# A four-layer graph and expert network on one core: destination list first, attributes in eight parts, tokens picked digit by digit, semaphores set by all engines

## The chip, the core and the metric

The kernel runs on one NeuronCore of a Trainium2 chip. The core has five engines with instruction streams of their own: PE (TensorE, matrix products), DVE (VectorE), ACT (ScalarE), POOL (GpSimd) and SP (SyncE, which issues most of the transfers). They meet only through semaphores. The metric is the device time of one execution in microseconds, the median of several runs.

## The reference, cut to what matters

3125 nodes with 256 features, 50000 edges (`src`, `dst`, sorted by `dst`, each with 64 attributes). Four layers; each adds a graph step and an expert or feed-forward step to `x`, both taken from the normalised `x`.

```python
x = x + gat_4_heads(layernorm(x), src, dst)             # sum of exp(-leaky(s)) * h[dst] over the edges of a src
x = x + top2_of_6_experts(layernorm(x))                 # router with a hidden layer, 3 products per expert
x = x + gat_2_heads(layernorm(x), src, dst)
x = x + top2_of_8_experts(layernorm(x))                 # 256 -> 1024 -> 256, gelu
x = x + two_gat_convs(layernorm(x), src, dst)           # softmax over the edges of a dst, plus self loops
# second half of the third layer: the N // 2 - 1 tokens with the highest score alone get the feed-forward
weights = x_n @ wr + br
_, idx = top_k(weights, k)                              # ties go to the lower index
y = gelu(x_n[sel] @ w1 + b1) @ w2 + b2
x = x + x_n + scatter(y * weights[sel])
# fourth layer: messages filtered by the edge attributes, summed over src
v = softplus(x_a @ Wi.T + bi) + segment_sum(softplus(x_a @ Wj.T + bj)[dst] * (edge_attr @ G.T), src)
for k in range(3): v = v + softplus(v @ R1[k].T + c1[k]) @ R2[k].T + c2[k]
x = x + softplus(v) @ Wv.T + bv
x = x + experts_routed_by_a_graph(layernorm(x), own_32768_edges)   # "router" edges among 2048 tokens
```

## The kernel before

Nodes lie in 25 tiles of 128 (`NT` = 25), `x` stays on the chip as `k.X`. The program is a row of some 40 stages. Each is a `with stage(...)` with buffers and semaphores of its own. At a stage's start POOL sets the semaphores to one (L80 to L82) and all engines meet in a barrier (L83); at its end they meet again (L89) and POOL clears the stage's semaphores (L92). So nothing of a stage overlaps the next.

A graph step needs the edges in lists by destination tile. `place_edges` makes such a list: DVE counts, ranks and places the edges of each of the 25 tiles, which gives every edge its row in a table in memory (`src_row`, `dst_row`, `r_row`). There are three: `os` (by `src`), `od` (by `dst`) and `or` (the router's edges). The edge arrays are 128 x 391 (`m` = 391), those of the router 128 x 256. The contents are then written to the table column by column, with one indirect DMA of 128 rows issued by POOL for each column: the class `Scatter` (L172), with records of 8 bytes (4 for `src_words`) that lie on the chip, or `StreamScatter`, which loads the 64 attributes of 16 columns at a time (L203) and scatters rows of 256 bytes (L212). Such scatters are given as `jobs` to stages where POOL has nothing else to do; the stage ends only when they have landed. `Spread` (L240 to L250) does the same for part of `src_words` on PE and DVE instead.

The order of stages, with their names in the code (the digit is dropped in the profile's tile names): `os`, `or`, `t0` (`make_table`), `e0` (`edge_pass`: 420 gathers on POOL), `f0` (`finish_attention`), `k1`, `c1`, `m1` (router, choice, experts by `feed_forward`), `t2`, `e2`, `f2`, `k3`, `c3`, `pt3` (`place_tokens`: a place in `rows3` for each token and expert), `od`, `m3` (`expert_groups`: 32 groups of 256 rows, each with two weight loads of 1 MB), `tr3`, `od_read`, twice `t4r`, `e4r`, `f4r`, then `k5`, `p5` (`pick_tokens`), `m5`, `t6` (`atom_tables`), `e6` (`edge_filter`), `r6`, `o6`, `or_read`, `t7`, `e7`, `s7`, `c7`, `k7`, `m7`.

The jobs before: `src_words` 75 columns by `Spread` in `or` and 97 in `t0`, 88 by POOL in `or` and 131 in `t0`; attributes 36, 26, 6 and 323 columns in `f0`, `k1`, `c1`, `m1`; the 391 of `od` in `m3`; the router's 38, 96 and 122 in `k5`, `p5`, `m5`. In `od` POOL sends the tokens' rows to `rows3` (`Send`, 50 indirect DMAs, L1826).

In `make_table` with a softmax (`t4r`, `t7`) POOL finds the maximum over partitions with `partition_all_reduce` when DVE has the least of each partition, and runs its jobs after that. `place_tokens` has `rows3` filled with zeros: POOL clears a buffer (L1741) and SP writes it four times. `pick_tokens` writes the scores to memory and reads them back as a row on every partition; DVE then compares all 3200 with each of its 25 columns, 74 instructions in all, to get each token's rank.

## Time and profile before

| | us |
|---|---|
| median of 3 runs (6739.81 to 6761.2) | 6748.81 |
| profiled execution | 6751.45 |
| its span | 6749.7 |
| busy PE | 5078.8 (75%) |
| busy DVE | 3910.1 (58%) |
| busy ACT | 2744.3 (41%) |
| busy POOL | 3795.7 (56%) |

The chain that ended last covers just the last stage (5% on PE) since it does not go back over a barrier, so the view of stretches is the one to read: one row per stage, with the busy time of each engine, the granted clock of PE as a share of 2.4 GHz, the share of the DMA engines and the rate. The zeros of `rows3` are 4 transfers of 2048 KB, 14.0 us each to landing; the weights of `m3` are 64 of 1024 KB, 7.8 us each.

### The profile page before, as it was taken

How to read it: one execution, taken by the hardware profiler on the slowest of the kernel's cores; microseconds unless marked ns; L12 is line 12 of the kernel's file. 1: busy time of each engine (PE TensorE's matmuls, PEld its weight loads, DVE VectorE, ACT ScalarE, POOL GpSimd, SP SyncE). 2: the span in 40 equal slices, each digit the busy share in tenths (PEclk: the TensorE clock that was granted, in tenths of full speed). 3: DMA queues.
4: the chain of work that ended last, by engine and by line, in shares of the span. 5: the costliest groups of instructions: out<-in, count | busy, mean ns of one | idle time of the engine just before them, and what ended most of it. 6: DMA issues, size and time to landing. Idle time of an engine off the chain costs nothing. (4 is left out here: it accounts for less than half of the span.)

```text
span 6749.7 us, 95169 instructions
## 1 busy us (share of the span) xinstructions
PE 5078.8 (75%) x22223; PEld 3806.2 (56%) x22223; DVE 3910.1 (58%) x14626; ACT 2744.3 (41%) x8472; POOL 3795.7 (56%) x3879
## 2 busy tenths in 40 slices
PE   2658865996887247793998688834779997899798
PEld 1346644665666146672666466623546665799576
DVE  7757763335666630014888588754367755799522
ACT  0135553222444111122787487710221124799411
POOL 3777765773776167724777277747347740577100
PEclk9878877998887578996999799957889988555699
DMA  2023331111334145652444344410034430000000
GB/s 108 20 58 105 107 81 52 59 59 57 106 105 93 67 121 140 134 156 85 106 105 104 66 106 105 101 19 14 9 93 132 131 80 5 8 8 8 18 12 19
DMA packets 330089, 500.21 MB, mean 74 GB/s; under 512 B 113630, under 2 KB 235305, under 8 KB 329001
## 3 DMA queue, kind: packets, MB, share of 16 engines
q0 software_dynamic: 161536, 325.25, 20.2%
q1 hardware_dynamic: 159320, 155.32, 8.2%
q10 hardware_dynamic: 8784, 14.76, 0.6%
q8 instruction: 147, 2.41, 0.1%
q14 instruction: 302, 2.47, 0.1%
HBM read 423.42 MB, written 71.62 MB: 73 GB/s over the span
## 5 line engine op out<-in xcount | busy, mean ns | idle before, releaser
L965 PE MATMUL e_psO<-e_ROWS,e_S 128*128 128x257 f32 (+3 forms) x4080 | 1265.6, 438 | 5.2 <-DVE e_ROWS L1047 4.2
L870 POOL DMA_INDIRECT e_ROWS<-table,src_other x840 | 821.5, 978 | 349.7 <-issue 239.8
L870 POOL DMA_INDIRECT e_ROWS<-table,dst_other x880 | 847.4, 963 | 280.9 <-issue 226.7
L965 PEld LDWEIGHTS e_psO<-e_ROWS,e_S 128*128 128x128 f32 x4080 | 826.7, 235 | 77.8 <-DVE e_ROWS L1047 7.2
L922 ACT ACTIVATE e_VAL<-e_S,e_FAR 128x128 f32<-128x128 f32 x2160 | 696.0, 390 | 233.0 <-DVE e_FAR L1124 217.2
L996 PE MATMUL e_psS<-ident,e_S 128*128 128x128 f32 x2040 | 508.1, 338 | 203.2 <-DVE e_S L1136 198.6
L2408 POOL DMA_INDIRECT e_ROWS<-table,src_other x420 | 399.8, 952 | 299.4 <-POOLq L83 171.7
L1634 PE MATMUL m_psA<-XT,m_W 128*128 x1440 | 408.4, 441 | 208.3 <-DMA m_W<-in_fw 142.1
L880 ACT ACTIVATE e_ST<-e_psS 128x256 f32<-128x256 f32 x1020 | 388.5, 381 | 402.2 <-PE e_psS L996 399.8
L1697 DVE SCALAR_TENSOR_TENSOR X<-m_psB,gates,X 128x256 f32 x275 | 133.1, 484 | 683.0 <-PE m_psB L1658 668.6
L996 PEld LDWEIGHTS e_psS<-ident,e_S 128*128 128x128 f32 x2040 | 280.6, 167 | 437.1 <-DVE e_S L1136 391.4
L980 PEld LDWEIGHTS e_psZ<-e_NB,e_ST 128*128 128x128 f32 x2400 | 393.7, 234 | 205.1 <-issue 199.0
L980 PE MATMUL e_psZ<-e_NB,e_ST 128*128 128x2 f32 (+1 forms) x2400 | 422.7, 282 | 76.3 <-DVE e_NB L1111 70.7
L1634 PEld LDWEIGHTS m_psA<-XT,m_W 128*128 128x128 f32 x1440 | 272.8, 193 | 340.1 <-issue 236.4
L172 POOL DMA_INDIRECT dst_table<-dst_rec,dst_row x391 | 374.4, 958 | 141.1 <-issue 118.6
L870 POOL DMA_INDIRECT e_ROWS<-table,r_other x320 | 357.7, 1118 | 149.1 <-issue 112.8
L1020 DVE TENSOR_TENSOR acc<-e_psO,acc 128x260 f32 (+1 forms) x840 | 357.2, 425 | 136.2 <-PE e_psO L965 74.8
L911 ACT ACTIVATE e_ROWS<-e_ROWS 128x64 f32<-128x64 f32 (+1 forms) x1260 | 369.3, 356 | 151.2 <-DVE e_ROWS L1055 144.4
L988 PE MATMUL e_psV<-ident,e_VAL 128*128 128x128 f32 x1520 | 359.7, 350 | 63.3 <-ACT e_VAL L922 56.9
L903 ACT ACTIVATE e_ROWS<-e_ROWS 128x256 f32<-128x256 f32 x880 | 399.5, 501 | 0.1
L212 POOL DMA_INDIRECT src_table<-m_job_rec,src_row x323 | 315.4, 976 | 103.2 <-issue 98.1
L1674 ACT ACTIVATE m_H<-m_psA,m_B 128x640 f32<-128x640 f32 x180 | 143.0, 794 | 509.1 <-PE m_psA L1634 508.9
(491 smaller groups left out, 10581.6 us busy)
## 6 DMA issues: line engine op xcount, KB each, us to landing
m_W<-in_mW SPq DMA_DIRECT2D x64, 1024.0 KB, 7.8
e_ROWS<-table,src_other POOLq DMA_INDIRECT x1260, 2.8
e_ROWS<-table,dst_other POOLq DMA_INDIRECT x880
src_table<-os_fill ACTq DMA_DIRECT2D x20, 672.0 KB
e_FE<-src_table SPq DMA_DIRECT2D x210, 64.0 KB
m_job_rec<-in_attr POOLq DMA_DIRECT2D x20, 512.0 KB
rows<-pt_zeros SPq DMA_DIRECT2D x4, 2048.0 KB, 14.0
m_XR<-rows SPq DMA_DIRECT2D x32, 256.0 KB
```

The source lines that it names most:

```text
L172: pool.indirect_dma_start(out=self.table, out_offset=bass.IndirectOffsetOnAxis(ap=self.row[0:here, c:c + 1], axis=0), in_=self.rec[0:here, ...
L870: pool.indirect_dma_start(out=ROWS[:, v, i, :], out_offset=None, in_=table, in_offset=bass.IndirectOffsetOnAxis(ap=other[:, c:c + 1], axis ...
L880: act.activation(ST[:, v, :, :], psS[:, v % 2, 0:G * P].rearrange("p (i n) -> p i n", n=P), ACT.Copy)\
L903: ins = act.activation(ROWS[:, v, i, 0:hd], ROWS[:, v, i, 0:hd], ACT.Copy, scale=ROWS[:, v, i, hd:tw])
L911: ins = act.activation(ROWS[:, v, 1, part], ROWS[:, v, 1, part], ACT.Copy, scale=ROWS[:, v, 1, h * f1 + hd:(h + 1) * f1])
L922: ins = act.activation(VAL[:, v, i, h, :], S[:, v, i, :], ACT.Copy, scale=FAR[:, v, i, h:h + 1])
L965: ins = pe.matmul(psO[:, v % 2, i % each, 0:tw], S[:, v, i, :], ROWS[:, v, i, :], start=(shared or i == 0), stop=(shared or i == G - 1))
L980: ins = pe.matmul(zeta(v)[:, i, :], ST[:, v, i, :], rhs, start=True, stop=True)
L988: ins = pe.transpose(psV[:, v % 2, n * P:(n + 1) * P], VAL[:, v, i, h, :], k.ident[:])
L996: ins = pe.transpose(psS[:, v % 2, i * P:(i + 1) * P], S[:, v, i, :], k.ident[:])
L1634: ins = pe.matmul(psA[:, n % 2, half, 0:HALF], w[:, i, c * P:(c + 1) * P], src(i, half), start=(i == 0), stop=(i == ks - 1))
L2408: pool.indirect_dma_start(out=ROWS[:, v, i, :], out_offset=None, in_=table, in_offset=bass.IndirectOffsetOnAxis(ap=other[:, c:c + 1], axis ...
```

## The change

Seven edits, in the order of the diff below:

1. Semaphores are set to one by all five engines in turn, and those of a stage that has ended are cleared at the start of the next.
2. `make_table` runs its POOL jobs ahead of `partition_all_reduce`.
3. The zeros of `rows3` are written in `e2`: DVE clears a buffer of 5 x 256 columns, SP writes it 13 times. `place_tokens` no longer does.
4. `pick_tokens` finds the score of the last token that is taken. A float is turned into two 16-bit integers of the same order; of each half, four digits to the base 16 are found: DVE compares all scores with 15 candidates, sums them per partition, PE adds the partitions up, DVE counts how many candidates have enough scores. Ties go by index through a product with a triangle.
5. In `atom_tables` the exponential is taken in place; the waits move accordingly. `residual_blocks` and `project_out` accept jobs, but get none.
6. `od` stands in the third stage, `or` beside the sends. `src_words` go 78 columns by `Spread` in `t0`, 124 by POOL in `od` and 114 in `t0`. The 391 scatters of the destination list are in `f0`, `k1`, `c1`, `m1` (36, 26, 6, 323); the router's 256 all in `m3`.
7. The attributes are scattered in eight parts: `t2` 40, `f2` 34, `k3` 42, `t40` 28, `t41` 28, `k5` 36, `m5` 118, `t6` 65. `p5` has none.

```diff
-IN_TABLE = 97
-IN_ROUTER = 88
+IN_TABLE = 78
+IN_LIST = 124
...
-        for sem in self.sems:
-            if not any(sem is z for z in self.from_zero):
-                self.nc.gpsimd.sem_inc(sem, 1)
-        self.nc.all_engine_barrier()
+        nc = self.nc
+        if Stage.ended:
+            nc.clear_and_free_semaphores(Stage.ended)
+        Stage.ended = self.sems
+        engines = (nc.vector, nc.scalar, nc.sync, nc.gpsimd, nc.tensor)
+        set_to_one = [sem for sem in self.sems if not any(sem is z for z in self.from_zero)]
+        for n, sem in enumerate(set_to_one):
+            engines[n % len(engines)].sem_inc(sem, 1)
+        nc.all_engine_barrier()
...
-    nc.clear_and_free_semaphores(st.sems)
...
+            for scatter in scatters:
+                scatter.run(pool)
             if softmax is not None:
                 pool.wait_ge(order, 1 + 4)
                 pool.partition_all_reduce(most[:], least[:], P, RED.max).then_inc(reduced, 1)
-            for scatter in scatters:
-                scatter.run(pool)
...
+                sp.wait_ge(zeroed, 1 + 1)
+                per_part = clear.shape[0] // P - 1
+                by_part = clear[0:per_part * P, :].rearrange("(p c) d -> p c d", p=P)
+                starts = range(0, per_part, TG)
+                for c in starts:
+                    w = min(TG, per_part - c)
+                    sp.dma_start(by_part[:, c:c + w, :], zeros[:, 0:w, :]).then_inc(empty, 16)
+                sp.wait_ge(empty, 1 + 16 * len(starts))
...
+            if clear is not None:
+                dve.memset(zeros[:], 0.0).then_inc(zeroed, 1)
...
-            pool.memset(zeros[:], 0.0).then_inc(zeroed, 1)
...
-            for q in range(parts):
-                sp.dma_start(by_part[:, q * w:(q + 1) * w, :], zeros[:]).then_inc(cleared, 16)
-            sp.wait_ge(cleared, 1 + 16 * parts)
...
-            sp.dma_start(flat.rearrange("t p -> p t"), sc[:], allow_slow_non_contiguous=True).then_inc(moved, 16)
-            sp.wait_ge(moved, 1 + 16)
-            sp.dma_start(row[:], flat.rearrange("t p -> (t p)").partition_broadcast(P)).then_inc(moved, 16)
...
+        @block.tensor
+        def _(pe):
+            for n in range(2 * digits + 2):
+                width = 1 if n % (digits + 1) == digits else ways - 1
+                pe.wait_ge(counted, 1 + n + 1)
+                pe.matmul(psum[:, 0:width], k.ones[:], cnt[:, 0:width], start=True, stop=True).then_inc(summed, 1)
+            pe.wait_ge(ties, 1 + 1)
+            pe.matmul(psum2[:, 0, 0:NT], k.tri[:], tie[:], start=True, stop=True).then_inc(ranked, 1)
+            pe.matmul(psum2[:, 1, 0:NT], k.ones[:], tie[:], start=True, stop=True).then_inc(ranked, 1)
 
...
+            def count(values, width):
+
+                asked[0] += 1
+                dve.tensor_reduce(cnt[:, 0:width], values, AX.X, ALU.add).then_inc(counted, 1)
+                dve.wait_ge(summed, 1 + asked[0])
+
+            def largest(values, needed, bound):
+
+                whole = [P, ways - 1, NT]
+                then(dve.memset(bound, 0.0))
+                for d in range(digits):
+                    step = float(ways ** (digits - 1 - d))
+                    then(dve.tensor_scalar(cand[:], k.iota[:, 1:ways], step, bound, ALU.mult, ALU.add))
+                    then(dve.tensor_tensor(cmp[:], values.unsqueeze(1).broadcast_to(whole),
+                                           cand[:].unsqueeze(2).broadcast_to(whole), ALU.is_ge))
+                    count(cmp[:], ways - 1)
+                    then(dve.tensor_scalar(ok[:], psum[:, 0:ways - 1], needed, 0.0, ALU.is_ge, ALU.add,
+                                           accum_out=digit[:]))
+                    then(dve.scalar_tensor_tensor(out=bound, in0=digit[:], scalar=step, in1=bound,
+                                                  op0=ALU.mult, op1=ALU.add))
...
-            for t in range(NT):
-                own = sc[:, t:t + 1]
-                steps = [
-                    lambda o: dve.tensor_scalar(o[:, t * P:NP], row[:, t * P:NP], own, 0.0, ALU.is_gt, ALU.add,
...
+            largest(hi[:], float(n_best), bound[0][:])
+            then(dve.tensor_scalar(over[:], hi[:], bound[0][:], None, ALU.is_gt))
+            count(over[:], 1)
...
+            largest(low[:], left[0][:], bound[1][:])
...
+            dve.tensor_scalar(tie[:], low[:], bound[1][:], None, ALU.is_equal).then_inc(ties, 1)
+            dve.wait_ge(ranked, 1 + 2)
+            then(dve.tensor_copy(total[:], psum2[:, 1, 0:NT]))
+            then(dve.tensor_tensor_scan(incl[:], ones_t[:], total[:], 0.0, ALU.mult, ALU.add))
+            then(dve.tensor_tensor(incl[:], incl[:], total[:], ALU.subtract))
...
-                dve.scalar_tensor_tensor(out=ab1[:, p, :, :], in0=XN[:, p, :, :], scalar=-1.0, in1=XN[:, p, :, :],
+                dve.scalar_tensor_tensor(out=ex1[:, p, :, :], in0=XN[:, p, :, :], scalar=-1.0, in1=XN[:, p, :, :],
...
-                    dve.wait_ge(exp2, 1 + it)
-                dve.scalar_tensor_tensor(out=ab2[:], in0=PRE[:, p, :, :], scalar=-1.0, in1=PRE[:, p, :, :],
+                    dve.wait_ge(row_made, 1 + it)
+                    dve.wait_ge(kept, 1 + it)
+                dve.scalar_tensor_tensor(out=ex2[:], in0=PRE[:, p, :, :], scalar=-1.0, in1=PRE[:, p, :, :],
...
-                place_edges(nc, k, "or", a["rdst"], a["rsrc"], rtable, r_row[:], r_rec[:], r_tile[:],
-                            r_hot[:], r_edges, jobs=[by_pool(2)], begins=r_begins[:], spread=by_pe(0))
+                place_edges(nc, k, "od", a["dst"], a["src"], dst_table, dst_row[:], dst_rec[:], by_dst[2][:],
+                            by_dst[3][:], edges, jobs=[by_pool(2)], begins=dst_begins[:], spread=by_pe(0))
...
+            d_cuts = [0, 36, 62, 68, m]
+
+            def d_part(n):
+                return [(Scatter, dst_row[:], dst_rec[:], dst_table, edges, d_cuts[n], d_cuts[n + 1])]
...
+        s_cuts = [0, 40, 74, 116, 144, 172, 208, 326, m]
+
+        def s_part(n):
+            return [(StreamScatter, src_row[:], a["attr"], src_table, edges, s_cuts[n], s_cuts[n + 1])]
+
+        with nc.sbuf_tensor("acc2", [P, NT, 258], F32) as acc, nc.sbuf_tensor("near2", [P, NT, 2], F32) as near:
+            table = nc.dram_tensor("table2", (NP, 258), F32, kind="Internal").ap()
+            make_table(nc, k, "t2", a["W1"], a["a1f"], a["a1n"], table, near[:], bias=a["b1"], jobs=s_part(0))
+            edge_pass(nc, k, "e2", table, *S, near[:], acc[:], clear=rows3)
+            finish_attention(nc, k, "f2", acc[:], 2, 128, 1, False, jobs=s_part(1))
...
-                tokens(nc, k, "k3", None, lg[:], a["Wr"], a["br"], rows=XR[:])
+                tokens(nc, k, "k3", None, lg[:], a["Wr"], a["br"], rows=XR[:], jobs=s_part(2))
...
+                place_edges(nc, k, "or", a["rdst"], a["rsrc"], rtable, r_row[:], r_rec[:], r_tile[:],
+                            r_hot[:], r_edges, jobs=[(Send, XR[:], to[:], rows3)], begins=r_begins[:])
             expert_groups(nc, k, "m3", rows3, results3, expert_of[:], a["mW1"], a["mb1"], a["mW2"], a["mb2"],
-                          a["affine"], ACT.Gelu, jobs=[(Scatter, dst_row[:], dst_rec[:], dst_table, edges, 0, m)])
+                          a["affine"], ACT.Gelu, jobs=[(Scatter, r_row[:], r_rec[:], rtable, r_edges, 0, rm)])
...
+                           jobs=s_part(3 + r))
...
-            tokens(nc, k, "k5", XT[:], sc[:], a["wr"], a["br5"], keep=True, jobs=r_part(0))
-            pick_tokens(nc, k, "p5", sc[:].squeeze(2), gates[:].squeeze(1), N // 2 - 1, jobs=r_part(1))
+            tokens(nc, k, "k5", XT[:], sc[:], a["wr"], a["br5"], keep=True, jobs=s_part(5))
+            pick_tokens(nc, k, "p5", sc[:].squeeze(2), gates[:].squeeze(1), N // 2 - 1)
             feed_forward(nc, k, "m5", XT[:], a["fw1"], a["fb1"], a["fw2"], a["fb2"], gates[:], ACT.Gelu_apprx_tanh,
-                         jobs=r_part(2))
...
+            atom_tables(nc, k, "t6", a["Wij"], a["bij"], table, acc[:], jobs=s_part(7))
```

POOL from the end of `tr3` to the gathers of `e40` before (`L92 ISA` clears semaphores, `L726 ISA` is a change of POOL's program and then the maximum over partitions; `src_table`, `dst_table` and `router_table` are the lists' tables):

```order
L2067 DMA tr_Y<-results,slot 128x256 x50
L89 UNCONDITIONAL_BRANCH
L92 ISA x2
L722 UNCONDITIONAL_BRANCH
L726 ISA
L726 ISA t_most<-t_least 128x1
L89 UNCONDITIONAL_BRANCH
L92 ISA
L861 UNCONDITIONAL_BRANCH
L870 DMA e_ROWS<-table_0,dst_other 128x257 x440
```

and now, from the same place (`L83 ISA` clears semaphores):

```order
L2075 DMA tr_Y<-results,slot 128x256 x50
L95 UNCONDITIONAL_BRANCH
L83 ISA x4
L727 UNCONDITIONAL_BRANCH
L208 DMA t_job_rec<-in_attr 128x1024
L208 DMA t_job_rec<-in_attr 128x768
L217 DMA src_table<-t_job_rec,src_row 53760x64 x28
L733 ISA
L733 ISA t_most<-t_least 128x1
L95 UNCONDITIONAL_BRANCH
L83 ISA x3
```

Twenty-eight scatters and two loads stand ahead of the change of program and the maximum, and the boundaries shown have two clears more each. Over the whole program POOL's boundaries have 100 clears instead of 39, and 75 settings of a semaphore instead of 503.

DVE at the start of `p5` before (`p_row` is the row of all scores, `p_cnt` the counts):

```order
L2126 TENSOR_SCALAR p_sc<-score 128x25
L2128 SCALAR_TENSOR_TENSOR p_sc<-past_end,p_sc 128x1
L2130 MEMSET p_cnt 128x75
L2137 TENSOR_SCALAR p_cmp,p_cnt<-p_row,p_sc 128x3200
L2139 SCALAR_TENSOR_TENSOR p_cmp,p_cnt<-p_row,p_sc,p_low 128x128
L2137 TENSOR_SCALAR p_cmp,p_cnt<-p_row,p_sc 128x3072
```

and now one digit, which stands there eight times, after 14 small operations (`p_psum` is what PE has added up):

```order
L2155 TENSOR_SCALAR p_cand<-iota,p_bound 128x15
L2156 TENSOR_TENSOR p_cmp<-p_hi,p_cand 128x375
L2146 TENSOR_REDUCE p_cnt<-p_cmp 128x15
L2159 TENSOR_SCALAR p_ok,p_digit<-p_psum 128x15
L2161 SCALAR_TENSOR_TENSOR p_bound<-p_digit,p_bound 128x1
```

The 74 comparisons with up to 3200 columns have become 74 instructions of 375 columns or fewer, with eleven waits for PE between them.

## Rows read from the trace of the kernel before

**Rows 1.** Stretches (start:end, us): length, busy time (instructions) per engine, clock, DMA.
```profile
102.10:233.40 131.30, 69.91 (x159) 28.24 (x159) 101.52 (x306) 0.00 (x0) 95.56 (x93) 0.91 0.04 5
236.50:412.10 175.60, 107.88 (x344) 64.25 (x344) 108.12 (x346) 22.02 (x81) 127.97 (x131) 0.80 0.09 24
...
1571.70:1631.00 59.30, 33.42 (x150) 24.62 (x150) 36.53 (x149) 11.15 (x31) 0.00 (x0) 0.82 0.22 68
2187.90:2227.10 39.20, 0.00 (x0) 0.00 (x0) 24.20 (x18) 18.82 (x15) 0.00 (x0) 0.50 0.00 0
2229.10:2299.70 70.60, 34.66 (x150) 30.18 (x150) 44.76 (x195) 12.41 (x36) 0.00 (x0) 0.50 0.00 0
2311.60:2337.30 25.70, 1.02 (x4) 0.93 (x4) 13.62 (x40) 0.00 (x0) 3.70 (x3) 0.50 0.77 327
2339.70:2426.30 86.60, 3.51 (x9) 1.70 (x9) 73.43 (x156) 0.00 (x0) 52.44 (x55) 0.50 0.26 86
2428.70:3042.60 613.90, 496.10 (x2176) 415.49 (x2176) 59.05 (x128) 122.61 (x257) 374.39 (x391) 0.92 0.57 145
3118.00:3169.80 51.80, 31.29 (x150) 23.84 (x150) 32.99 (x155) 21.51 (x81) 0.38 (x1) 0.83 0.22 74
...
4505.70:4638.20 132.50, 0.00 (x0) 0.00 (x0) 97.75 (x153) 0.00 (x0) 93.77 (x98) 0.50 0.07 13
...
2930.00:3040.00 110.00, 102.26 (x470) 85.92 (x468) 11.74 (x26) 23.25 (x49) 0.00 (x0) 1.00 0.46 151
```

**Rows 2.** Groups of instructions by line, PE in 2428.7:2923: first matmul of a group.
```profile
L1972 PE MATMUL m_psT<-ident,m_XR 128*128 128x128 f32 x107 | 22.5, 346 | 97.9 <-DMA m_AF<-in_affine 94.3 <-PE m_psB L1999 3.6
```

**Rows 3.** The same view of POOL in `or`, `f0`, `k1` and `od`.
```profile
L172 POOL DMA_INDIRECT src_words<-src_word,src_row x88 | 95.0, 1080 | 26.8 <-issue 26.8
...
L212 POOL DMA_INDIRECT src_table<-f_job_rec,src_row x36 | 47.4, 1316 | 13.9 <-issue 10.7 <-DMA f_job_rec<-in_attr 3.2
...
L212 POOL DMA_INDIRECT src_table<-k_job_rec,src_row x26 | 25.0, 961 | 11.3 <-issue 7.6 <-DMA k_job_rec<-in_attr 3.7
...
L1826 POOL DMA_INDIRECT rows<-XR,to x50 | 51.8, 1036 | 15.1 <-issue 10.5 <-DMA rows<-XR,to 4.6
```

**Rows 4.** The same view of DVE in `f2`.
```profile
L1241 DVE SCALAR_TENSOR_TENSOR f_h<-f_h,f_ex 128x1280 f32<-128x1280 f32 x5 | 7.5, 1493 | 13.2 <-ACT f_ex L1279 13.2
```

**Rows 5.** Timeline of POOL (start, duration, idle before): end of `or`, start of `f0`.
```profile
223.66 0.96 POOL L172 DMA_INDIRECT src_words<-src_word,src_row  x1 [0.30 <-issue]
...
972.49 1.15 POOL L203 DMA_DIRECT2D f_job_rec<-in_attr  x2 [18.52 <-PEq L89]
976.86 1.98 POOL L212 DMA_INDIRECT src_table<-f_job_rec,src_row  x1 [3.21 <-DMA f_job_rec<-in_attr]
```

**Rows 6.** Lines L82 and L92: count, duration in ns (least/median/most).
```profile
L82 POOLq EVENT_SEMAPHORE  x503: 17/17/17, 0.8 to 6349.3; - x168
...
L92 POOLq DRAIN  x40: 54/83/136, 11.1 to 6749.5; - x40
L92 POOLq EVENT_SEMAPHORE_RANGE_CLEAR  x40: 44/132/308, 11.2 to 6749.6; - x40
```

**Rows 7.** Timeline of DVE: first operation of `c3` (1 semaphore), of `t41` (23).
```profile
2300.47 0.36 DVE L1515 TENSOR_REDUCE c_m<-logits 128x25 f32<-128x200 f32 x1 [0.97 <-PEq L83]
...
3781.73 0.27 DVE L612 MEMSET t_zeros<- 128x257 f32 x1 [2.84 <-PEq L83]
```

**Rows 8.** Timeline of DVE in `pt3`.
```profile
2312.00 3.31 DVE L1771 TENSOR_SCALAR pt_member<-gates 128x200 f32<-128x200 f32 x1
...
2316.89 0.17 DVE L1774 TENSOR_SCALAR pt_tot_i<-pt_psum 128x8 int32<-128x8 f32 x1 [1.19 <-PE pt_psum L1758]
...
2327.45 0.21 DVE L1809 TENSOR_TENSOR to<-pt_to_f,pt_no_slot 128x50 int32<-128x50 f32 x1
```

**Rows 9.** Timeline of POOL: setup, and the maximum over partitions in `t40`.
```profile
9.56 0.23 POOL L137 IOTA set_iota_i<- 128x128 int32 x1 [7.51 <-issue]
...
3166.78 0.38 POOL L726 PARTITION_ALL_REDUCE t_most<-t_least  x1 [60.05 <-DVE t_least L708]
```

176 lines of the change are left out of this document (90 added, 86 removed).

## The prediction

> **What bounds the kernel now.** I read the stretches by stage first, because every stage ends in a barrier of all five engines and the question is which engine arrives last in each [rows 1]. The page's averages (PE 75%, POOL 56%) say nothing of that. Four of the long stages, the edge passes, issue 420 or 440 gathers on POOL and are not touched by the edit, except for a little zeroing in one. What the edit touches are 11 shorter stages, the work between stages, and the list of scatters that POOL carries beside each.
>
> In the token pick (4505.7 to 4638.2) DVE is busy 97.75 of 132.5 us and POOL, with 96 scatters of the router list, 93.77 [rows 1]. In the router list stage POOL's 88 scatters end last, in pt3 the write of zeros does. In the expert stage PE is busy 496.1 of 613.9 us, and waits 94.3 us at its first matmul of a group for a load [rows 1, 2]. The profiled execution took 6751.45 us, 2.6 above the median 6748.81; the sum is made on 6751.45.
>
> **A scatter's price.** Busy and issue idle of one group, divided by its count: 1.384 us in the router list stage beside a busy DVE, 1.254 in k1, 1.614 in f0, where DVE runs operations of 1.5 us as it does in f2 [rows 3, 4]. A streamed part (attributes) has to wait for its first piece: in f0 it is issued at 972.49 and the first scatter goes at 976.86, 4.4 later [rows 5]; with 0.6 from the stage's start to the issue, 5.0. Behind the last scatter of the router list stage lie 8.8 us (223.66 + 0.96 to 233.4) until the stage ends [rows 1, 5]. For a part of 30 to 40 scatters I take a tail of 4.5, with 0 and 8.8 as bounds. So a streamed part of n ends at 5 + n x pitch + 4.5.
>
> **Between stages.** POOL sets 503 semaphores before, each 17 ns long [rows 6]; but with 1 of them DVE is idle 0.97 us across the boundary and with 23 it is idle 2.84, so one costs (2.84 - 0.97)/22 = 0.085 us [rows 7]. The built program leaves 75 on POOL, and the other engines set theirs at the same time: 428 x 0.085 = -36.4. What speaks against it is in the order: semaphores freed one stage late come back in pieces, and POOL now has 100 range clears instead of 39, each with a drain. A pair lasts 0.083 + 0.132 us, and two gaps of 0.068 (0.085 less the 17 ns) make it 0.35: 61 x 0.35 = +21.4 [rows 6]. Net -15. Without the gaps it is -23; if a pair takes as much as 0.6 it is 0.
>
> **The lists.** The third stage now builds the destination list with 124 scatters for 88. The first goes about 1 us in; 93 at 1.384 while DVE is busy, 31 at 1.254, a tail of 5: 173.6 for 131.3, +42 (all fast +34, all slow with the whole tail +50) [rows 1, 3, 5]. t0 has 114 scatters for 131, and there DVE only waits for POOL at the end (108 of 175.6 busy): 17 x 1.28 = -22 (-21 to -24) [rows 1, 3]. The 19 columns fewer on PE are beside that. The router list in the place of the destination list has 256 columns for 391, so DVE is done earlier and POOL's 50 sends decide: 1 + 50 x 1.338 + 5.5 = 73.4 for 86.6, -13 (-19 to -10) [rows 1, 3].
>
> **pt3.** The zeros go. DVE's last operation ends at 2327.66, 16.1 into the stage, and one of 200 columns took 3.31 us at its start while POOL's memset ran; I take 2.9 off that (0.21 at 50 columns and 1.49 at 1280 make 0.37 at 200). 16.1 - 2.9 + 0.4 = 13.6 for 25.7: -12 [rows 1, 4, 8]. The zeros return in e2: a memset of 1280 columns (about 1.1 us by the 1.49 of the same width) and 8 MB of writes beside gathers which POOL's issue bounds. +1.5, bounds 0 and +8 [rows 4].
>
> **Attributes in eight parts.** t2, 40 scatters: 5 + 40 x 1.3 + 4.5 = 61.5 for 59.3, +2 (0 to +6; with f0's pitch +15). f2, 34 scatters in 39.2 us: 21 of them go at 1.614 beside DVE's 1.5 us operations until 39.2, 13 at 1.254 behind them, then the tail: 60, +21 (+13 to +26). k3, 42: 67.6 even at 1.384, under 70.6, so DVE's work hides it. k5 streams 36 where 38 went directly: 4 us later at the start, 2 x 1.384 less behind it, +1.2 on POOL beside a DVE that ends as late: 0 (0 to +2) [rows 1, 3, 4]. t40, 28 scatters: the maximum over partitions now stands behind them, and with it POOL's change of program. The one change of program that POOL waits out in this trace costs 7.51 us, in setup; that before the maximum lay under 60.05 us of idle time [rows 9]. 5 + 28 x 1.254 to 1.384 + 1.4 for landing + 7.5 is 49.0 to 52.7, where it now starts at 3166.78 - 3118.0 = 48.8. I take +2 (0 to +4). The second time, in t41, nothing is loaded: 0.
>
> The Trainium skill (GPSIMD Engine Reference, section Instruction dispatch) has this as a rule: the first call of freshly loaded Pool code costs some 6 us without an instruction of its own in the profile. By that estimate the term would be +0.5 at the middle instead of +2. The row of setup shows 7.51, and I go by the row.
>
> m5 gets 118 scatters for 122 and t6 65 where PE and DVE have 129 us: hidden, as m1's are. The rewritten waits of t6 cost nothing by the order of DVE's work: the two operations waited for stand ahead on DVE itself.
>
> **The expert stage.** POOL has 256 scatters beside it instead of 391. PE's wait of 94.3 us for m_AF falls on the scatters' time; per scatter 0.241, and 135 fewer give -32 [rows 1, 2]. Nothing in the rows proves that the scatters cause it: the lower bound is 0, the upper is all of PE's idle time, 117.8 x 135/391 = 41.
>
> **The token pick.** It gets 74 DVE instructions. 34 stand outside the digits, of 50 columns or fewer: a row of 50 columns takes 0.21; I take 0.215 with the wait: 7.3. Three answers of PE outside the digits: DVE waited 1.19 for two matmuls; one I take as 0.8: 0.8 + 0.8 + 1.2 = 2.8 [rows 8]. A digit has five: candidates 0.2, compare of 375 columns 0.58 (0.21 at 50 columns, 1.49 at 1280, so 0.55 between, and a wait), sum over 375 0.55, PE's answer 0.8, test with accumulator 0.33, new bound 0.2: 2.66, eight times 21.3 [rows 4, 8]. With 0.6 at the ends 32 us for 132.5: -100.5. With digits of 2.2 or 4.0 it is -104 or -90. The scatters that covered the rest are gone from this stage, so no cover is lost.
>
> **Sum.** -15 + 42 - 22 - 13 - 12 + 1.5 + 2 + 21 + 2 - 32 - 100.5 = -126. 6751.45 - 126 = 6625.5 for a profiled run, and 6623 for the median. The independent bounds put it between about 6590 and 6672.
>
> **Rivals.**
> (a) The expert stage does not get faster: PE waits on the loads by their own size (a group moves 2 MB, the stage 145 GB/s). For it: the stage's DMA share is 0.57 and the scatters' data tiny. Against it: from 2930 on, when the last scatter is out, PE is busy 102.26 of 110 us at the same 151 GB/s [rows 1]. Then -94: 6655.
> (b) The attribute scatters run at f0's 1.614 in every stage that was nearly full: t2 74.1 (+12.8 over my term), f2 64.4 (+4), k3 77.3 (+6.7), k5 36 x 0.23 (+8), t40 +8, t41 +3. Together +43: 6666. Against it: only f0 and f2 have operations of 1.5 us on DVE, and the same list in k1 ran at 1.254.
> (c) Slower than before: the same mechanism further on. The stages t2, f2, k3, k5, t40 and t41 hold 208 scatters. At f0's pitch 83 us of gain remain, and 83/208 = 0.40, so it decides at a pitch of 2.0. At 2.3 the sum is 6666 + 208 x 0.69 = 6810. Nothing in rows 3 comes near 2.0 [rows 3].
> (d) The semaphores bring the full -36 and the clears nothing: 6602.
>
> **How the numbers follow.** Forecast 0.66, (a) 0.17, (b) 0.10, (c) 0.02, (d) 0.05. The range 6590 to 6672 holds the forecast with its bounds, (a), (b) and (d); outside lie (c) and sums of several bounds at once, near 0.15. About 0.3% (20 us) is what a measurement of this kernel can tell from no change. All but (c) and a small part of the rest are faster by more: faster 0.96, within 0.3% 0.02, slower 0.02.
>
> **What would show it.** In the new profile: the token pick near 32 us with eight equal rounds of DVE, PE, DVE; the third stage near 174; f2 near 60 with POOL last; pt3 near 14; the expert stage near 582 with the wait for m_AF at about 62; in t40 a gap of some 7.5 us on POOL ahead of the maximum. The boundaries with many semaphores shrink from 2.9 to about 1.5 of DVE idle, those with one grow. I am wrong if the expert stage stays at 614, if streamed parts run above 1.5 us in k3 or t2, or if a digit takes over 4 us.

## The result, and the profile after

The median after is 6557.49 us (4 runs, 6552.17 to 6562.92) against 6744.93 before (4 runs), a ratio of 0.9718 with a 95% interval of 0.9698 to 0.9738. The profiled execution took 6562.92 us for 6751.45: 188.5 less. I had forecast 126 less and at most 161 (6590); the kernel is faster than my range.

The stretches after, to be read against [rows 1] (same columns: length, busy time and instructions of PE, PE's weight loads, DVE, ACT, POOL, then clock, DMA share, GB/s). In order: third stage, `t0`, `t2`, `f2`, `k3`, `pt3`, the place of `od` (now `or`), `m3`, `t40`, `k5`, `p5`.

```profile
98.80:281.10 182.30, 71.42 (x159) 27.32 (x159) 120.43 (x306) 0.00 (x0) 141.24 (x129) 0.84 0.04 5
282.50:440.20 157.70, 94.58 (x306) 57.10 (x306) 96.73 (x308) 22.01 (x81) 111.64 (x114) 0.78 0.10 27
1591.40:1653.90 62.50, 33.79 (x150) 24.86 (x150) 36.74 (x149) 11.04 (x31) 40.55 (x43) 0.80 0.36 106
2204.00:2263.60 59.60, 0.00 (x0) 0.00 (x0) 24.31 (x18) 18.82 (x15) 41.20 (x37) 0.50 0.11 38
2264.70:2339.30 74.60, 34.65 (x150) 30.14 (x150) 45.75 (x195) 12.40 (x36) 42.07 (x45) 0.50 0.13 37
2350.90:2364.30 13.40, 1.02 (x4) 0.93 (x4) 10.58 (x40) 0.00 (x0) 0.23 (x2) 0.50 0.00 1
2365.10:2443.20 78.10, 3.12 (x9) 1.70 (x9) 56.76 (x156) 0.00 (x0) 56.81 (x55) 0.50 0.28 92
2444.40:2962.90 518.50, 473.59 (x2176) 398.29 (x2176) 59.05 (x128) 122.40 (x257) 245.09 (x256) 0.99 0.52 171
3037.30:3092.00 54.70, 32.65 (x150) 24.91 (x150) 33.63 (x155) 21.50 (x81) 28.50 (x31) 0.81 0.35 104
4362.40:4424.60 62.20, 35.24 (x150) 29.72 (x150) 32.93 (x135) 17.39 (x56) 41.57 (x39) 0.50 0.13 39
4425.40:4456.00 30.60, 7.08 (x24) 5.93 (x24) 19.69 (x82) 0.00 (x0) 0.00 (x0) 0.50 0.00 0
```

The lengths against my terms, taken between the barriers:

| | predicted, us | measured, us |
|---|---|---|
| between stages, 39 stretches | -15 | 63.1 to 38.9: -24.3 |
| third stage | +42 | 131.3 to 182.3: +50.9 |
| `t0` | -22 | 175.6 to 157.7: -17.9 |
| `e2` | +1.5 | 554.1 to 547.9: -6.3 |
| `t2`, `f2` | +2, +21 | +3.3, +20.3 |
| `k3`, `k5` | 0, 0 | +4.0, +3.0 |
| `pt3`, place of `od` | -12, -13 | -12.3, -8.6 |
| **`m3`** | **-32** | **613.9 to 518.5: -95.4** |
| `t40`, `t41` | +2, 0 | +2.9, +1.4 |
| `p5` | -100.5 | 132.5 to 30.6: -102.0 |
| all others | 0 | -7.5 |
| sum | -126 | -188.5 |

One term carries the miss. The view of lines, PE in the whole of `m3`, before and after: the first matmul of a group, and the first product behind it.

```profile
L1972 PE MATMUL m_psT<-ident,m_XR 128*128 128x128 f32 x128 | 25.8, 335 | 100.5 <-DMA m_AF<-in_affine 94.3 <-PE m_psB L1999 6.2
L1984 PE MATMUL m_psA<-m_XE,m_W 128*128 128x256 f32 x1024 | 247.2, 403 | 0.6 <-PE m_psB L1999 0.6
```

```profile
L1980 PE MATMUL m_psT<-ident,m_XR 128*128 128x128 f32 x128 | 21.4, 292 | 35.9 <-DMA m_AF<-in_affine 20.0 <-PE m_psB L2007 15.6 <-PE m_psA L1992 0.3
L1992 PE MATMUL m_psA<-m_XE,m_W 128*128 128x256 f32 x1024 | 228.5, 381 | 0.5 <-PE m_psB L2007 0.5
```

The 94.3 us of waiting for `m_AF` became 20.0, all of it at the first two groups; PE's idle time in the stage fell by 72.9 us in all. The other 22.5 us are PE's own: 496.1 us busy at a granted clock of 0.92 before, 473.6 at 0.99 now. Nearly all of that lies in the two lines that follow a wait; the third, `m_psB`, takes 228.6 us in both. While the 256 scatters run and after they are out, `m3` looks alike (clock 0.98 and 1.00; 91% and 93% of each stretch busy):

```profile
2444.40:2768.00 323.60, 294.49 (x1355) 247.83 (x1356) 38.04 (x82) 78.59 (x165) 244.98 (x256) 0.98 0.55 176
2770.00:2960.00 190.00, 177.10 (x814) 148.70 (x812) 20.69 (x46) 42.66 (x90) 0.00 (x0) 1.00 0.48 163
```

These scatters cost the stage nothing, then, and what I had divided by 391 does not belong to each of them.

### The profile page after: what moved, and what is told of

It reads as the page before. It is cut to its first block and busy times, and to the rows that moved or that the text cites. A ratio compares the mean times of both kernels' runs of the same rounds, so it can differ in the third digit from the quotient of the medians.

```text
span 6561.1 us, 95168 instructions
## 1 busy us (share of the span) xinstructions
PE 5051.6 (77%) x22209; PEld 3790.9 (58%) x22209; DVE 3822.5 (58%) x14518; ACT 2745.4 (42%) x8472; POOL 3840.1 (59%) x3897
## 5 line engine op out<-in xcount | busy, mean ns | idle before, releaser
L177 POOL DMA_INDIRECT dst_table<-dst_rec,dst_row x391 | 389.4, 996 | 176.6 <-issue 118.0
L1656 PE MATMUL m_psA<-XT,m_W 128*128 x1440 | 408.0, 441 | 73.9 <-PE m_psB L1680 22.5
L1656 PEld LDWEIGHTS m_psA<-XT,m_W 128*128 128x128 f32 x1440 | 272.3, 192 | 205.8 <-issue 99.1
L1008 PEld LDWEIGHTS e_psV<-ident,e_VAL 128*128 128x128 f32 x1520 | 246.9, 194 | 166.6 <-ACT e_VAL L942 132.5
```

The source lines that it names most:

```text
L177: pool.indirect_dma_start(out=self.table, out_offset=bass.IndirectOffsetOnAxis(ap=self.row[0:here, c:c + 1], axis=0), in_=self.rec[0:here, ...
L1008: ins = pe.transpose(psV[:, v % 2, n * P:(n + 1) * P], VAL[:, v, i, h, :], k.ident[:])
L1656: ins = pe.matmul(psA[:, n % 2, half, 0:HALF], w[:, i, c * P:(c + 1) * P], src(i, half), start=(i == 0), stop=(i == ks - 1))
```

## Experiments: what slowed the expert stage before

Where no ratio is given, a version ran once, and its stage lengths are read from that one profile. Stages that no edit touched differ from profile to profile, `m1` by 6 us (447.2 to 453.5); `m3` with the router list alone differed by 1.3 (517.3 to 518.6).

**Three questions at once: content, place, number.** Between the two kernels, `m3` differs in the list that is scattered, in its number of scatters and in where its buffers lie. Theory A: what is scattered. Theory B: placement. My prediction's step: number.

```diff
 # kernel after: destination list back into m3, router list into r6
-  a["affine"], ACT.Gelu, jobs=[(Scatter, r_row[:], r_rec[:], rtable, r_edges, 0, rm)])
+  a["affine"], ACT.Gelu, jobs=[(Scatter, dst_row[:], dst_rec[:], dst_table, edges, 0, m)])
...
-  residual_blocks(..., a["resb2"])
+  residual_blocks(..., a["resb2"], jobs=[(Scatter, r_row[:], r_rec[:], rtable, r_edges, 0, rm)])
```

> The kernel after, with the 391 scatters of the destination list (sent a second time, same contents) beside the expert groups and the 256 of the router list moved into the residual stage. Question: which of three things took m3 from 613.9 to 518.5 us. Theory A (what m3 carries: the destination list's scatters themselves, or their number, slow the loads): m3 is 600 to 620 us, as before the change. Theory B (where the buffers lie: rows3, results3, the lists have moved in DRAM and SBUF): m3 stays within 515 to 530 us although all 391 scatters are back, and the wait for m_AF stays under 30 us. My prediction's own step (0.24 us of PE wait per scatter) would give 518.5 + 135 x 0.24 = 551. Residual stage: 163 us without a job; 256 scatters at 1.3 make it about 335.

`m3` took 599.7 us. With the list, the slowness came back into the kernel after, and with the buffers of after.

```diff
 # kernel before: router list in m3, destination list in a stage of its own (send_list) after tr3
+            send_list(nc, "x3", (Scatter, dst_row[:], dst_rec[:], dst_table, edges, 0, m))
```

> The kernel before, with the router list's 256 scatters (sent a second time) beside the expert groups; the 391 of the destination list follow in a stage of their own behind the result gathers, which adds about 391 x 1.27 = 500 us to the whole but leaves m3 alone to be read. Theory A (kind or number of the scatters): m3 falls from 613.9 to about 520 (kind) or to about 580 (number, in proportion). Theory B (where the buffers lie): m3 stays slow as long as scatters run, which is now until about 330 us into it instead of 500: 570 to 614, with PE's wait for m_AF above 60 us.

518.6 us: the kernel before, with its own placement, is as fast as after once the router list is in `m3`. Placement falls.

```profile
2429.70:2948.30 518.60, 473.64 (x2176) 398.78 (x2176) 59.01 (x128) 122.65 (x257) 245.60 (x256) 0.99 0.52 171
```

The floor, with `jobs` of `m3` left empty:

> The kernel after with nothing on POOL beside the expert groups (the router list's 256 scatters moved into the residual stage): the floor of m3. If the 256 router scatters cost nothing there, m3 is 515 to 518.5 us; if they cost 0.1 us or more each, it is 490 or less. Everything else as after.

517.5 us. 256 router scatters cost 0.9 us in all, less than the stage varies by. PE's wait for `m_AF` is 17.6 us without any scatter.

```profile
2443.40:2960.90 517.50, 473.77 (x2176) 398.22 (x2176) 58.99 (x128) 122.51 (x257) 0.00 (x0) 0.99 0.51 171
```

The kernel before with `0, 256` in place of `0, m`, and the rest in the extra stage:

> The kernel before with 256 of the 391 destination scatters beside the expert groups, the other 135 in a stage of their own behind the result gathers (about +175 us on the whole). My prediction's step (time in proportion to the scatters) gives m3 582. Under theory A by kind or B by place, m3 loses about what fell in the first 330 us of it before: groups 7 to 13 had a pitch above 17.7 us for 15.8, so 560 to 590. Under theory C (it is a matter of phase: the slowdown sets in only after a fixed number of scatters or at a later moment) m3 is 520 to 540.

567.9 us: +50 over the floor for 256, +82 to +96 for 391. Within this list the cost does grow with the number. But the growth is uneven: the interval between the last results of two groups is 15.4 to 17.4 us at most groups and 18.4 to 29.5 at others (the last one, 7.7, aside), and the first above 20 (29.0, 29.0, 27.3 us) begins at scatter 100, 100 and 102 in the kernel before and in these two runs with the destination list. The same position in the list is also the same time in the stage there, so this only suggests that the addresses count.

The number alone, as a second job of `m3` with the first 135 columns of the router list again:

> The kernel after with 391 scatters beside the expert groups, all from the router list (its 256 columns and the first 135 of them once more). By number (my prediction's step) m3 would be 518.5 + 135 x 0.24 = 551 or more. By kind (only the destination list's scatters disturb) it stays at 518 to 520.

518.2 us. Number falls, and with it the step of my prediction.

**What is special in the destination list.** It is sorted by destination (the reference sorts the edges); the router's edges are in random order. By the code, slots are counted by tile, then partition, then column, and a slot's row is `slot % 128 * 440 + slot // 128`, in records of 8 bytes. A tile of 128 nodes has 2048 edges on average, 16 to a partition, in consecutive columns. So the slots of neighbouring partitions are about 16 apart, and partitions p and p + 8 write touching records: where it is exactly 16, one scatter writes eight runs of 16 touching records. The next scatter, 1.27 us later, goes 3520 bytes on. I had this the other way round (touching records in scatters that follow each other, 3520 bytes inside one), and the expectations from here on argue with that picture. What they changed is the order of the columns:

```diff
 # class Shuffled(Scatter), used for the destination list in m3; router list in r6
-        for n, c in enumerate(range(self.start, self.end)):
+        for n in range(total):
+            c = self.start + n * self.STEP % total        # STEP = 173
```

> The 391 scatters of the destination list beside the expert groups (599.7 us when sent in the order of their columns), each scatter unchanged but sent in the order column = n x 173 mod 391. The list is sorted by destination, so scatters that follow each other write neighbouring 8-byte records. Theory L (neighbouring records in the same stretch of memory, written shortly after each other, are what disturbs): m3 falls to 518 to 530. Theory S (it is the pattern inside one scatter: 128 records at a fixed distance of 440 x 8 = 3520 bytes): m3 stays at 585 to 610, with the slow groups elsewhere.

544.3 us. The order alone takes 55 of 82 us away, but 27 stay: neither number that I had written down. Then the addresses, spread out by a factor (`widen` multiplies `dst_row` ahead of `m3`, the target is a scratch table):

```diff
+            dve.tensor_scalar(row, row, 8, None, ALU.mult).then_inc(made, 1)
...
+        wide_table = nc.dram_tensor("wide_table", (P * cols * 8, 2), I32, kind="Internal").ap()
```

> The same 391 scatters in the order of their columns, into a scratch table with eight times the distance: neighbouring records lie 64 bytes apart and the 128 of one scatter 28160 bytes apart. A small stage ahead multiplies the row numbers by 8. Theory L: m3 falls to 518 to 530. Theory S: m3 stays slow or gets slower, 570 to 650, since a larger power of two lies in the distance. The destination table itself was complete before.

519.5 us, nearly the floor. The same order with a step of 19, on the kernel before and timed:

> The kernel before with one thing changed: the 391 destination scatters beside the expert groups go in the order column = n x 19 mod 391. Then columns less than 8 apart (records within 64 bytes) are at least 20 scatters or 25 us apart, nearly all 41 and more; with the step of 173 columns 7 apart followed after 9 scatters, and m3 was 544.3. Theory L (records within the same 64 bytes written shortly one after the other): m3 518 to 525 and the whole kernel 6745 - 92 = 6653, ratio 0.986. Theory S (the fixed distance inside one scatter has a part of its own, about the 26 us that were left at 173): m3 540 to 550, ratio 0.990.

```profile
2430.20:2955.30 525.10, 474.66 (x2176) 399.58 (x2176) 59.01 (x128) 122.64 (x257) 374.72 (x391) 0.98 0.58 169
```

`m3` 525.1 us for 613.9; the whole takes 6659.27 us, ratio 0.9901 (0.9884 to 0.9917) against the kernel before in the same round (6725.76). So one line, the order of the columns, brings most of what the change brought to this stage. By the medians it is worth 66 us (1%), not the 89 of the profiled stages. Outside `m3` the two profiled executions agree (6135.8 and 6136.3 us), so it may be `m3` of the kernel before that takes a different time from round to round: the medians of that kernel ranged from 6726 to 6777 us. No profile of it from that round exists.

The factors 2 and 4:

> As the run at eight times the distance (m3 519.5), now at twice: neighbouring 8-byte records lie 16 bytes apart, 4 columns share 64 bytes. If what matters is that records share 64 bytes while they are written one after the other, m3 is between: 540 to 600. If they must touch (8 bytes apart), it is 518 to 522. If it is something of the old distance of 3520 bytes inside a scatter, now 7040, any value is open, and it tells nothing of neighbours.

> The same at four times the distance: 32 bytes between neighbours, 2 columns share 64 bytes. With 64 bytes as the unit m3 is 520 to 560 and under the run at 16 bytes; with 32 bytes as the unit it is 518 to 522 while the run at 16 bytes is above 530.

544.6 and 520.2 us. The four distances in one view (stretches of `m3`, each from its own kernel; 8 bytes, then 16, 32, and as a yardstick 391 router scatters):

```profile
2438.50:3038.20 599.70, 492.70 (x2176) 412.60 (x2176) 59.00 (x128) 122.59 (x257) 374.96 (x391) 0.93 0.56 148
```

```profile
2443.20:2987.80 544.60, 477.41 (x2176) 401.29 (x2176) 59.06 (x128) 122.63 (x257) 374.31 (x391) 0.97 0.57 163
```

```profile
2443.00:2963.20 520.20, 473.84 (x2176) 398.37 (x2176) 59.05 (x128) 122.31 (x257) 374.32 (x391) 0.99 0.57 171
```

```profile
2441.00:2959.20 518.20, 473.52 (x2176) 398.20 (x2176) 59.02 (x128) 122.51 (x257) 374.40 (x391) 0.99 0.54 171
```

POOL is busy 374 to 375 us in all four and the DMA share is 0.54 to 0.57: neither shows the trouble by itself, and the rate only repeats the length, since the bytes are nearly the same. Share times length does: 336, 310, 297 and 280 us of busy DMA engines. So do PE's busy time, through the clock, and the wait for `m_AF`, here at 8, 16 and 32 bytes:

```profile
L1980 PE MATMUL m_psT<-ident,m_XR 128*128 128x128 f32 x128 | 25.1, 329 | 97.8 <-DMA m_AF<-in_affine 90.5 <-PE m_psB L2007 7.2
```

```profile
L1980 PE MATMUL m_psT<-ident,m_XR 128*128 128x128 f32 x128 | 22.6, 302 | 59.5 <-DMA m_AF<-in_affine 50.9 <-PE m_psB L2007 8.7
```

```profile
L1980 PE MATMUL m_psT<-ident,m_XR 128*128 128x128 f32 x128 | 21.5, 292 | 38.9 <-DMA m_AF<-in_affine 23.0 <-PE m_psB L2007 15.6 <-PE m_psA L1992 0.3
```

Two transfers of the stage take longer (the view of DMA issues; before between 2540 and 2834, after between 2444.4 and 2768; the last column is the median time to landing, in us):

```profile
m_W<-in_mW SPq DMA_DIRECT2D x28, 1024.0 KB, 9.1
results<-m_Y SPq DMA_DIRECT2D x15, 256.0 KB, 7.3
```

```profile
m_W<-in_mW SPq DMA_DIRECT2D x43, 1024.0 KB, 5.5
results<-m_Y SPq DMA_DIRECT2D x19, 256.0 KB, 2.2
```

The second one is what the stage's length follows. SP issues all of them in turn, and ahead of a load of weights it waits until the results of an earlier group have landed; the next group's rows and `m_AF` stand behind that load. SP's waits in `m3` (the view of waits: total, times, longest), before and after:

```profile
SPq L1922 <- DMA results<-m_Y: 142.1, 30, 12.0
```

```profile
SPq L1930 <- DMA results<-m_Y: 52.8, 30, 2.0
```

| what `m3` carries | `m3`, us | SP's wait for the results, us |
|---|---|---|
| 391 sorted, kernel before | 613.9 | 142.1 |
| 391 sorted, kernel after | 599.7 | 134.4 |
| 256 sorted | 567.9 | 99.1 |
| 391 at 16 bytes | 544.6 | 85.3 |
| 391 in steps of 173 | 544.3 | 84.3 |
| 391 in steps of 19 | 525.1 | 65.9 |
| 391 at 32 bytes | 520.2 | 55.4 |
| 391 at 64 bytes | 519.5 | 53.7 |
| 391 of the router | 518.2 | 54.6 |
| none | 517.5 | 51.8 |

In every row what the stage has over 517.5 is within 7 us of what SP's wait has over 51.8. So the first to suffer is a write, the store of 256 KB, and the loads are issued late behind it. Whether the weights are slow by themselves too the runs do not separate: behind a late store, loads are issued closer together.

What follows: scatters of touching 8-byte records, sent in sorted order beside this stage, make its store of results land late. Another order of the columns takes away two thirds of the loss or more, and 32 bytes between neighbours nearly all of it. The Trainium skill (Collectives: The Full Stack, section Rules for kernel authors) asks for the buffers of collectives to be aligned to 32 bytes because the hardware then avoids a read-modify-write. The step between 16 and 32 bytes in these runs fits that, but no run here shows the memory itself, and the random scatters, which hardly ever fill 32 bytes at once either, cost under 1 us.

The mechanism stays open. Replaying the placement in the code with the reference's edges gives a count, not a measurement: on average 60 of the 128 records of a scatter fall into 32 bytes that another record of the same scatter has touched, and 31 into 32 bytes that one of the eight scatters before has. Steps of 173 and 19 leave the 60 and remove the 31, and yet cost 27 and 8 us; at 16 bytes it is 40 and 17, and 27 us; at 32 bytes none. So sharing inside one scatter cannot be all of it, and neither count orders the times. The distance between scatters that follow each other (3520 bytes in sorted order) changed with the order and with the factor too, and no run changed it alone.

## Experiments: the other terms

**Semaphores.** All sets back on POOL, the late clears kept:

```diff
-        engines = (nc.vector, nc.scalar, nc.sync, nc.gpsimd, nc.tensor)
+        engines = (nc.gpsimd,)
```

> The kernel after, with all 503 semaphore sets on POOL again and the late clears kept. The 39 stretches between stages sum to 63.1 us before and 38.9 after. If a set costs POOL 0.085 us (428 of them return) and they decide every boundary, the sum is 38.9 + 36.4 = 75.3, with 61 more pairs of drain and clear at 0.2 us as the difference from 63.1. If it was the later clearing that saved, the sum stays at 40 to 50.

The stretches between stages sum to 72.3 us, so 428 sets cost 33.4, or 0.078 each, and 72.3 - 63.1 = 9.2 is left for the 61 more pairs of drain and clear and their later place, or 0.15 each. DVE's idle time ahead of its first operation in `t41`, after and in this run, with 2.84 in [rows 7]:

```profile
3700.36 0.27 DVE L617 MEMSET t_zeros<- 128x257 f32 x1 [1.57 <-PEq L89]
```

```profile
3713.73 0.27 DVE L617 MEMSET t_zeros<- 128x257 f32 x1 [3.15 <-PEq L89]
```

**Where attributes should go.** POOL ended 194.8 us before `m3` did, and random rows cost nothing there. So the parts of `t2`, `f2` and `k3` were put behind the router list:

```diff
-        s_cuts = [0, 40, 74, 116, 144, 172, 208, 326, m]
+        s_cuts = [0, 116, 144, 172, 208, 326, m]
...
-  ACT.Gelu, jobs=[(Scatter, r_row[:], r_rec[:], rtable, r_edges, 0, rm)])
+  ACT.Gelu, jobs=[(Scatter, r_row[:], r_rec[:], rtable, r_edges, 0, rm)] + s_part(0))
```

> A version meant to beat both: the attribute parts of t2, f2 and k3 (116 scatters) leave these stages and stand behind the router list beside the expert groups, where POOL ends 194.8 us before the stage does. Gain: t2 62.6 to 59.4, f2 59.6 to 39.2, k3 74.6 to 70.6, together -27.6. If scatters to random rows cost m3 nothing, also those of 256 bytes, m3 stays at 518.5 with POOL's last at about 495 us, and the time is 6557.5 - 27.6 = 6530. If 256-byte scatters disturb the loads as the destination list's did (0.2 us each) m3 is 541 and the time 6553.

6543.35 us (ratio 0.9651, 0.9629 to 0.9673; the kernel before took 6773.4 in this round). `m3` 519.0, `f2` 39.2, `k3` 70.6, `t2` 60.5: -26.5 in the three stages. The profiled span gained 18.2; the difference lies in stretches that this edit does not touch (`m1`, `e2`, `e40`, `e6` and the time between stages, +2.5 to +2.7 each), which vary so from run to run.

**The start of a streamed stage.** `k3` and `k5` lost 3 to 4 us where I had 0, and in `t2`, `k3`, `t40`, `t41` and `k5` PE's first operation came later: in `k5` 6.7 us into the stage before and 9.6 after, in `t40` 12.6 and 14.0. Smaller first pieces:

```diff
-        self.pieces = [(c, min(c + self.PIECE, end)) for c in range(start, end, self.PIECE)]
+        for size in [4, 4, 8] + [self.PIECE] * (end - start):
```

> The version with the attributes of t2, f2 and k3 beside the expert groups (6543 us), with streamed pieces of 4, 4, 8 and then 16 columns in place of 16 throughout. Theory: the 3 us that t40, t41 and k5 lost at their start come from the first pieces (0.5 MB each, two in a row) going ahead of the stage's own loads. Then k5 goes from 60.1 to 58.5, t40 from 53.8 to 52.5, t41 from 51.6 to 50. If the loss comes from the scatters beside DVE's work, nothing changes or it gets 1 us worse by the additional issues on POOL.

> The version with small first pieces and 116 attribute columns in m3, whose single time was 6526.5, timed in rounds beside the one above. If the small pieces are worth what t40, t41, k5 and t2 showed (1.3, 1.9, 0.2, 0 us), it is 6540 on a chip where the version with pieces of 16 was 6543. If 6526.5 was this version's time, the whole gain must come from stages without a streamed job, and the median is 6527.

First operation of PE in `t40`: before (stage from 3118.1), after (from 3037.4), small pieces (from 3007.7):

```profile
3130.70 3.11 PE L741 MATMUL t_psT<-ident,t_XN 128*128 128x128 f32 x10 [91.13 <-DVE t_XN L526]
```

```profile
3051.41 3.11 PE L746 MATMUL t_psT<-ident,t_XN 128*128 128x128 f32 x10 [91.56 <-DVE t_XN L531]
```

```profile
3019.92 3.12 PE L750 MATMUL t_psT<-ident,t_XN 128*128 128x128 f32 x10 [90.08 <-DVE t_XN L535]
```

12.6, 14.0, 12.3 us: in `t40` the loss at the start is that of the first pieces and is recovered, and `t40` takes 52.5 and 53.1 us in the two runs. With pieces of 16 it is 53.2 to 55.3 in ten profiles, with the first operation at 13.8 to 14.5. In `k5` it is not shown. Small pieces gave 59.9 and 59.5 us for 62.2; but with pieces of 16 and the same 36 columns, eight other profiles have 59.7 to 60.8 (PE's first operation at 7.1 to 7.5 us) and one 62.3. Most of the 3 us that `k5` lost is a difference between executions, then. The single 6526.52 us of the first run owed the rest to stages without a streamed job; timed, the version has 6539.89 us (ratio 0.9647, 0.9634 to 0.9660).

**Two other splits** of the attributes, with small first pieces: `s_cuts` of `[0, 28, 164, 188, 326, m]` with the first part in `m1` and none in `t40` and `t41`, and `[0, 136, 156, 192, 316, m]` with none in `m1` and `t40`.

> The best version I can point to: attributes in five parts, 28 behind the destination list in m1 (where POOL ends 41.6 us early), 136 behind the router list in m3 (POOL ends 33.7 early with 116), 24 in k5, 138 in m5 (32.8 early with 118), 65 in t6, and the small first pieces. t40 and t41 return to 51.8 and 49.8 (-2.0 and -1.8 against the version with 116 in m3), k5 to 59. All m stages keep their time: m1 450.5 to 453, m3 518 to 519, m5 195 to 196. Time 6543 - 5 = 6538. If one of the long stages becomes POOL's, it is m3: 392 scatters at 1.27 = 498 plus pieces, or m5: 138 x 1.35 = 186.

> The version with small first pieces, its attributes in five parts: 136 in m3 (POOL ended 8.4 us early with that), none in t40, 20 in t41, 36 in k5, 124 in m5, 75 in t6 (where POOL ended 20 us early with 65). m1 keeps the destination list's 323 alone, since 28 more made it 455.8 for 450. Against the split with 116 in m3: t40 -1, t41 -0.5, m5 +0.5: 6530 to 6540, not to be told from the next run by more than 2 us if each stage start varies by 1 to 2 us from run to run.

6535.48 us (4 runs; 0.9718, 0.9702 to 0.9734, in a round where the kernel before took 6725.76) and 6537.37 us (5 runs; 0.9649, 0.9636 to 0.9663, where it took 6777.15). In the first, `m1` took 455.8 us, 2.3 more than in any other profile: with 28 more scatters POOL's last one was issued 5.1 us before the end instead of 41.7. The stretch of `m1` in that run, and after:

```profile
1137.40:1593.20 455.80, 406.40 (x1560) 291.49 (x1560) 145.28 (x300) 95.19 (x120) 340.24 (x355) 0.98 0.10 17
```

```profile
1139.80:1590.30 450.50, 406.24 (x1560) 291.40 (x1560) 145.31 (x300) 94.96 (x120) 310.00 (x323) 0.99 0.09 13
```

All four versions are faster than the kernel before in their own round, and 14 to 22 us under the median after. The kernel after was not timed beside them; the nearest is the run with 391 router scatters, once 6559.43 us in the round of the 6543.35. Which of the four is best these runs do not tell, since the ratios lean on a kernel before whose median differs by 51 us between rounds.

## Why the prediction was wrong, step by step

- **The expert stage: the step that failed.** I put PE's wait for `m_AF` down to the scatters, which was right for all but the 17.6 us that are there without any, and divided it by their number, which was not. The term was -32 for a measured -95.4. The upper bound of 41 stood on the same division, so the range could not hold it. 391 random scatters cost under 1 us, 391 sorted ones 82 to 96: what counts is where they write and in what order, and it reaches PE through SP's wait for the store of results. That some groups went at 15.5 us and others at 29 beside scatters of even pitch stood in the trace of before, and an even price per scatter cannot make that. The second omission was the clock: fewer waits also raised it from 0.92 to 0.99, worth 22.5 us of PE time.
- **Rival (a)**, loads slow by their own size, was wrong, and for the reason that I gave: behind the last scatter PE had hardly waited.
- **Token pick:** right. A digit takes 2.51 us in the first half and 2.57 in the second where I had 2.66, and the stage 30.6 for 32. One digit on DVE, from a timeline of `p5` (start, duration, idle before):

```profile
4431.19 0.23 DVE L2155 TENSOR_SCALAR p_cand<-iota,p_bound 128x15 f32<-128x15 f32 x1
4431.46 0.55 DVE L2156 TENSOR_TENSOR p_cmp<-p_hi,p_cand 128x375 f32<-128x375 f32 x1
4432.04 0.54 DVE L2146 TENSOR_REDUCE p_cnt<-p_cmp 128x15 f32<-128x375 f32 x1
4433.28 0.17 DVE L2159 TENSOR_SCALAR_CACHE_REDUCE p_ok<-p_psum 128x15 f32<-128x15 f32 x1 [0.70 <-PE p_psum L2128]
4433.38 0.08 DVE L2159 DVE_READ_ACCUMULATOR p_ok<-p_psum 128x1 f32 x1
4433.50 0.16 DVE L2161 SCALAR_TENSOR_TENSOR p_bound<-p_digit,p_bound 128x1 f32<-128x1 f32 x1
```

- **Third stage:** +50.9 for +42. I took 1.384 us per scatter beside a busy DVE, from a stage whose DVE places the router list's 256 columns. Beside the 391 of the destination list a scatter costs (103.3 + 25.8)/85 = 1.52 while DVE is busy, and 1.26 once it is done. POOL in the two parts of the stage:

```profile
L177 POOL DMA_INDIRECT src_words<-src_word,src_row x85 | 103.3, 1215 | 25.8 <-issue 25.8
```

```profile
L177 POOL DMA_INDIRECT src_words<-src_word,src_row x37 | 35.4, 958 | 11.3 <-issue 11.3
```

- **Destination list's old place, `t0`:** -8.6 for -13 and -17.9 for -22. The 50 sends went at 1.43 us each where I took 1.338; they became slower beside fewer columns on DVE, so the width of DVE's operations alone does not set the pitch. What is behind the rest in `t0` is open.
- **Boundaries:** -24.3 for -15. A set costs 0.078 us (I had 0.085), a pair of drain and clear 0.15 (0.35). Of the two gaps that I had added hardly anything is left: the drain and the clear alone last 0.062 and 0.048 us now. Rival (d), which gave the clears nothing, is 12 off, my term 9.
- **`t2`, `f2`, `t40`:** within 1.5 us. The change of POOL's program in `t40` did not show: POOL sat idle 9.99 us ahead of the maximum, waiting for DVE, and whatever loading there was lay under it. Of the Trainium skill's rule (GPSIMD Engine Reference, section Instruction dispatch) for the first call of loaded code, this row shows nothing either way.

```profile
3088.97 0.38 POOL L733 PARTITION_ALL_REDUCE t_most<-t_least  x1 [9.99 <-DVE t_least L713]
```

- **`k3`, `k5`, `t41`:** I asked only whether POOL would end before DVE. It does (16.5 us before the end in `k3`). I had not asked what the first pieces do to the start of the stage: PE's first operation comes 0.4 to 3.2 us later. In the other profiles with the same jobs `k3` is 72.0 to 73.7 us and `k5` mostly about 60, for 74.6 and 62.2 here. So the change costs `k3` 1.4 to 3.1 us and `k5` about 1, and the rest is a difference between executions.
- **`e2`:** -6.3 for +1.5. The stage's first gather took 7.29 us before and 0.99 after, which is as much as the whole difference:

```profile
1633.65 7.29 POOL L870 DMA_INDIRECT e_ROWS<-table,src_other  x1 [84.42 <-SPq L89]
```

```profile
1655.93 0.99 POOL L890 DMA_INDIRECT e_ROWS<-table,src_other  x1 [7.84 <-POOLq L89]
```

It was 7.28 or 7.29 in all four profiles of kernels built on before, and 0.98 or 0.99 in all 14 built on after, also where `t2` carries no scatter. Why is open. The means of `e2` over these profiles are 554.8 and 549.6 us, so about 1 us may be left for the write of 8 MB.
- **Rivals (b) and (c):** without the wait for the first piece the streamed scatters went at 1.26 us in `k3`, 1.27 in `t2` and 1.46 in `f2`, not at 1.614. Both were wrong.
- **The other terms together:** without `m3` they sum to -94 for a measured -93.1. That is luck: stages that took longer than I had (third stage, `t0`, the place of `od`, `k3`, `k5`, `t40`, `t41`) make some 27 us, and shorter ones (boundaries, `e2`, the stages that I left at 0) 26 the other way.

## What to carry to other kernels

A wait that falls on a time in which other transfers run must not be divided by their number before it is known what in them does the harm: look first whether the victims are hit evenly. Then follow the wait back through the queue: the load that PE waited for was late because the store ahead of it was. Small records that many scatters write to neighbouring addresses should be written in another order, or 32 bytes apart, when a stage with loads and stores of its own runs beside them; here one line of order was worth 89 us of the profiled stage and 66 us of the medians. And background transfers belong beside the stage with the most idle time of POOL, in small pieces at first.
